# Order of TensorE's work in an attention step: weighted products and row sums behind head 2's scores and the second maxima tile

## What was changed

In all units but the last, `weighted` and `sums` of a step are issued after head 2's scores and the second (late) maxima tile instead of ahead of them; in the last unit only the previous unit's second `sums` moves. The use counts of the PSUM ring follow the new order, and ScalarE copies the row sums after the third exponential of a step instead of the second. ScalarE's copies of the outputs stay after the second exponential.

```diff
 def score_use(u, s, h):
-    return SUSES * u + HG * s + h + (1 if first or (s, h) > (SUM1 + 1, 1) else 0) + (1 if (s, h) > ((SUM0_LAST + 1, 3) if is_last(u) else (SUM0 + 1, 1)) else 0)
+    return SUSES * u + HG * s + h + (1 if first or (s, h) > (SUM1 + 1, 2) else 0) + (1 if (s, h) > ((SUM0_LAST + 1, 3) if is_last(u) else (SUM0 + 1, 2)) else 0)
...
 def sum_use(u, h):
-    return SUSES * u + (HG * (SUM0_LAST + 1) + 5 if is_last(u) else HG * (SUM0 + 1) + 3) if h == 0 else SUSES * (u + 1) + (0 if is_last(u) else HG * (SUM1 + 1) + 2)
+    return SUSES * u + (HG * (SUM0_LAST + 1) + 5 if is_last(u) else HG * (SUM0 + 1) + 4) if h == 0 else SUSES * (u + 1) + (0 if is_last(u) else HG * (SUM1 + 1) + 3)
...
-                        if h == 1 and s == SUM1 + 1 and exists(u - 1):
+                        if h == 2 and s == SUM1 + 1 and exists(u - 1):
                             sums(u - 1, 1)
-                        if (s, h) == ((SUM0_LAST + 1, 3) if is_last(u) else (SUM0 + 1, 1)):
+                        if (s, h) == ((SUM0_LAST + 1, 3) if is_last(u) else (SUM0 + 1, 2)):
                             sums(u, 0)
...
                     next_scores(0)
                     maxima(early)
                     next_scores(1)
-                    if not is_last(u):
-                        weighted(u, r, turn, s)
-                    if s == SUM1 and exists(u - 1):
-                        sums(u - 1, (r - 1) % RING, 1)
-                    if s == SUM0 and not is_last(u):
-                        sums(u, r, 0)
                     next_scores(2)
                     if s == ROWS and exists(u + 1):
                         mx.transpose_rows(pe, u + 1, (r + 1) % RING, ident)
                     maxima(late)
+                    if not is_last(u):
+                        weighted(u, r, turn, s)
+                        if s == SUM0:
+                            sums(u, r, 0)
+                    if s == SUM1 and exists(u - 1):
+                        sums(u - 1, (r - 1) % RING, 1)
                     next_scores(3)
```

## The program it belongs to

```python
x = hidden_state                                   # (4, 1024, 512), 16 heads of 32
n = layernorm(x)
q, k, v = split_head(n @ Wq.T + bq), split_head(n @ Wk.T + bk), split_head(n @ Wv.T + bv)
probs = softmax(einsum('bhqd,bhkd->bhqk', q, k) / sqrt(32))
a = merge_heads(einsum('bhqk,bhkd->bhqd', probs, v)) @ Wo.T + bo
x = x + layernorm(a)
# feed-forward: dense (512, 512) plus a top-2 mixture of 8 low-rank experts of rank 16
x = x + layernorm(ffn(layernorm(x)))
```

## The kernel as it stood

| what | before |
|---|---|
| time, median of 3 runs | 1446.53 us (1443.48 to 1451.23) |
| the profiled execution | 1434.49 us, span 1432.7 us |
| busy shares of the span | PE 97%, PEld 61%, DVE 69%, ACT 56%, POOL 66% |
| 350 to 1100 us (attention) | PE 744.67 of 750 us, DVE 556.88, ACT 534.41, POOL 708.85; granted clock 1.00 |
| one exponential, mean (L1030) | 598 ns, x960 |
| one matmul record of weighted (L1139), mean | 608 ns, x2048 |
| weighted products of steps that follow one another begin at | 703.40, 706.47, 712.62, 716.55, 719.62, 722.70 us |
| row sums (L1163) lie between the last two steps named at | 713.50 us, 1.04 us long |

### Its profile

The page is one execution under the profiler, slowest core; times in us unless marked ns, Lnnn a source line. Parts: engine busy times, 40 slices in busy tenths (PEclk is TensorE's granted clock), DMA queues, the critical chain, the costliest instruction groups (busy, mean ns, idle before and its releaser), DMA issues.

```text
span 1432.7 us, 23731 instructions
## 1 busy us (share of the span) xinstructions
PE 1383.9 (97%) x7088; PEld 867.3 (61%) x7088; DVE 994.0 (69%) x1598; ACT 796.3 (56%) x1444; POOL 951.2 (66%) x440
## 2 busy tenths in 40 slices
PE   6999999989999999999999999999999999999995
PEld 5887888864455544545445545554454368888884
DVE  5444334677777777777777777777775978888783
ACT  5323222115677776777677767777677744444442
POOL 0000000005899999999999999999999158888873
PEclk9999999999999999999999999999999999999998
DMA  7477544638477768768768767776876125444431
GB/s 285 156 193 269 178 176 148 185 139 186 96 174 166 162 150 184 166 148 185 158 150 179 169 153 176 167 159 152 185 191 143 40 80 137 122 130 131 122 101 38
DMA packets 124967, 222.95 MB, mean 156 GB/s; under 512 B 16196, under 2 KB 67012, under 8 KB 117188
## 3 DMA queue, kind: packets, MB, share of 16 engines
q1 hardware_dynamic: 116232, 158.79, 39.3%
q0 software_dynamic: 8640, 62.92, 21.6%
HBM read 98.92 MB, written 59.24 MB: 110 GB/s over the span
## 4 chain that ended last, share of the span: by engine, by line
PE 68%; DMA 3%; DVE 3%; issue 1%; ACT 1%; POOL 1%; SPq 0%; POOLq 0%; DVEq 0%; ACTq 0%
PE a_s L1127 18%; PE a_o L1139 17%; PE m_pm L612 15%; PE a_s L77 9%; PE a_o L77 4%; PE m_pm L77 3%; PE a_s L1163 2%; DMA m_q<-m_c_lo 1%; DVE a_acc_p L1079 1%; PE m_pm L1652 1%; DVE m_nmax L627 1%; DMA a_acc_p<-a_probs 1%; PE m_pm L1127 1%; DMA den_d<-a_den 1%; ACT a_probs L1030 0%
## 5 line engine op out<-in xcount | busy, mean ns | idle before, releaser
L627 DVE TENSOR_REDUCE m_nmax<-m_pm 128x1 f32<-128x1024 f32 x512 | 602.7, 1218 | 187.9 <-PE m_pm L612 185.8
L1030 ACT ACTIVATE a_probs<-a_s 128x512 f32<-128x512 f32 x960 | 525.1, 598 | 200.0 <-PE a_s L1127 179.8
L1127 PE MATMUL a_s<-m_q,m_k 98*128 98x512 f32 x960 | 369.2, 425 | 6.6 <-DVE a_ones L1113 4.3
L1127 PEld LDWEIGHTS a_s<-m_q,m_k 98*128 98x128 f32 x960 | 181.0, 189 | 244.2 <-ACT a_probs L1030 176.3
L612 PE MATMUL m_pm<-m_k,m_q 96*128 96x512 f32 x1024 | 325.4, 400 | 3.4 <-DVE m_nmax L627 3.4
L945 POOL TENSOR_TENSOR a_acc_b<-a_acc_b,a_probs 128x2048 f32<-128x2048 f32 x60 | 283.2, 4721 | 3.2 <-ACT a_probs L1030 0.5
L1139 PE MATMUL a_o<-a_probs,a_vs 128*32 128x512 f32 x2048 | 277.2, 608 | 3.6 <-ACT a_probs L1030 2.7
L612 PEld LDWEIGHTS m_pm<-m_k,m_q 96*128 96x128 f32 x1024 | 191.4, 190 | 44.9 <-DVE m_nmax L627 8.0
L945 POOL TENSOR_TENSOR a_acc_p<-a_probs 128x2048 f32<-128x2048 f32 x30 | 139.3, 4644 | 109.7 <-ACT a_probs L1030 109.7
L241 POOL TENSOR_TENSOR q_rstd<-q_veps,q_mhalf 128x4 f32<-128x4 f32 x8 | 8.1, 1013 | 227.9 <-DVE q_veps L316 227.9
L945 POOL TENSOR_TENSOR a_acc_b<-a_probs 128x2048 f32<-128x2048 f32 x30 | 147.2, 4907 | 3.4 <-ACT a_probs L1030 3.4
(11 more groups left out here) (139 smaller groups left out, 1965.1 us busy)
## 6 DMA issues: line engine op xcount, KB each, us to landing
a_acc_p<-a_probs POOLq DMA_DIRECT2D x60, 1024.0 KB, 8.5
qk_hi<-q_o_hi SPq DMA_DIRECT2D x64, 256.0 KB, 2.4
qk_lo<-q_o_lo SPq DMA_DIRECT2D x64, 256.0 KB, 2.5
m_q<-qk_hi SPq DMA_DIRECT2D x32, 512.0 KB, 6.6
m_k<-qk_hi SPq DMA_DIRECT2D x32, 512.0 KB, 10.2
v_d<-q_o_v SPq DMA_DIRECT2D x32, 256.0 KB, 2.3
m_q<-qk_lo SPq DMA_DIRECT2D x16, 512.0 KB, 8.7
m_k<-qk_lo SPq DMA_DIRECT2D x16, 512.0 KB, 5.4
```

Of the source, the lines that this page charges most:

```text
L627: self.nc.vector.tensor_reduce(self.nmax[:, r, m:m + 1], self.pm[:, m % 2], AX.X, ALU.max, negate=True).then_inc(self.taken[m % 2], 1)
L1030: nc.scalar.activation(probs[:, (ESTEPS * r + s) % SLOTS, h], score_bank(u, s, h), ACT.Exp, scale=SCALE).then_inc(s_taken, 1)
L1127: nc.tensor.matmul(score_bank(u, s, h), mx.k[r][0:STACK, h, kt * P:(kt + 1) * P], mx.q[r][0:STACK, h, half * QH:(half + 1) * QH], start=Tr ...
```

## Expected

The prediction took TensorE to bound the attention stage at 3.07 us a steady step. Terms of 36, 18 and 7 us, the last partly hidden, made about 57 us: 1503 us, 8 times in 10 between 1468 and 1520.

## Timing with the edit

Slower: a run takes 3.1% more time than it did.

The kernel after the change takes 1488.3 us (median of 4 runs, 1485.58 to 1491.01) against 1445.01 us before (median of 4, 1438.98 to 1451.23). The ratio is 1.0313, with a 95% interval of 1.0284 to 1.0343: 43 us slower. The two profiled executions lie 51 us apart, since that of before, at 1434.49 us, was shorter than any of its four timed runs.

The account below looks back on a forecast made before the run.

Parts of the forecast that it names:

- its largest term: Steady attention steps: the loop grows from 3.07 to about 3.2 us, 0.15 more over 240 steps, 36 us.
- the case that steady steps cost nothing: If a bank comes free early enough in steady steps, only copy and transposition terms stay, near 1471 us.
- The step that failed: Steady steps: head 2's scores wait for the fourth exponential's bank, making the loop about 3.2 us, 0.15 more than 3.07.
- The mis-sized term: In the steady-step loop: weight load until its matmul, 0.24 us, ahead of head 2's scores.
- The outputs' copy: ScalarE's copy, after the second exponential, starts when weighted products end, delaying two exponentials TensorE awaits; 30 copies, 18 us.
- The transposition: It waits for the early tile's reduction, no longer hidden by weighted products: perhaps 0.5 us in 14 units, 7 us, partly hidden.
- The way to a faster kernel: 0.37 us weight-load idle is a true exponential wait, 0.1 us a step hidden, copies' delay absorbed: near 1425 us; faster 0.07.

## Afterwards

### Why the prediction was right in direction and range, and wrong in a step

The main cause of the slowdown is not in the steady steps (those with neither ScalarE's copy of the outputs, nor row sums, nor the transposition) but in two places of each unit, the steps with the copy and the step with the transposition. With the copy moved behind the third exponential and the old order in the transposing step, and the new order everywhere else, the kernel took 1450.5 us: 38 of the 43 us came back (ratio to before 1.0049 instead of 1.0313). By the two profiles the steps themselves account for 14 and 7 of these, and the back edges of the attention loop for 15: the half units across the three edges took together 20 us more than normal ones in the changed kernel, and 5 with both places mended.

Point by point:

- **Direction and size.** The prediction was 1503 us, slower, in a range of 1468 to 1520; measured were 1488.3. The sum of 57 us (its terms of 36, 18 and 7 make 61, of which it took part of the last as hidden) came near the measured 43 in part by luck: its largest term was not there, and the loop's back edge, a dearer transposition and the row sums took that place. For the case that steady steps cost nothing the prediction named 1471 us. That case held, and the kernel took 17 us more.
- **The step that failed: 0.15 us in each of 240 steady steps, 36 us.** The prediction said that head 2's scores would wait for the fourth exponential, and that the loop from one start of the weighted products to the next would take about 3.2 us (its terms add up to 3.25). The wait is there, but the loop takes 3.08, against 3.07 before: weighted products 1.00 (730.12 to 731.12), scores until their exponential 0.53, exponential 0.60, from its end to the start of the released weight load 0.05, weight load until its matmul about 0.10 (the load starts at 732.30, the matmul, by the end of its pair at 732.80 and the 0.40 us of a lone score matmul, at 732.40), and 0.81 until the next weighted products. The mis-sized term is the weight load, 0.24 in the prediction. In the kernel before a load did start 0.24 us ahead of its matmul, but while the matmul ahead was still running; that is the time it stood ready, not the time it needs. The Trainium skill, page "Advanced Engine Details and Errata", section "TensorE Details", says that a matmul can start before its weight load completes; the trace agrees, with a load of 0.19 us and a matmul some 0.10 us behind its start.
- **The outputs' copy: forecast 18 us, right.** The step takes 3.66 us instead of 3.07, 29 times, 17 us. With the copy one exponential later, and nothing else changed, it took 3.17 us, and the kernel 1468.1 us.
- **The transposition: forecast 7 us, too small.** TensorE waits 0.83 us for the reduction of the early tile and the two steps there take 0.84 us longer, 14 times, 12 us. The old order in this step alone took away 0.50 us of it, and the kernel took 1473.6 us.
- **Not foreseen: the loop's back edge, 16 us in the profiled execution.** The attention loop has three back edges there. Behind each TensorE stops in its first weighted products, 3.0 to 3.3 us in place of 0.3 to 0.8, and runs at about half the clock for some microseconds more (granted 0.56 from 551.8 to 559 us). The stop ends 2 to 3 us after a packet of instructions has landed, and with the accumulating DMA issued later, and TensorE's program untouched, it vanished at all three edges. That kernel took 1480 us, only 8 less than the changed one, as the late DMA made ScalarE wait 15.5 us for slots of exponentials. The Trainium skill, page "Runtime: NRT & Kernel Launch", section "Instruction fetch mechanics", says that a taken branch whose target is not in the present window forces a DMA fetch before execution goes on; the trace agrees in so far as a packet of 0.02 MB lands ahead of each resumption.
- **Not foreseen: 0.1 us in each step with row sums**, 3 us in all.
- **The way to a faster kernel** that the prediction named, that the weight loads' idle time ahead of the weighted products is a true wait for exponentials, was not there: that idle time is still 0.37 us in the new order, where the exponentials are long done.

What stays open: how the last 8 us of the kernel with both places mended are made up. By the lengths of its steps 3 us are left at the copies, 5 at the transpositions, 3 at the row sums and 2 in the steady steps, which is already more than 8, and its profiled execution, the slowest of seven, has a stop of 1.9 us and 11.9 us of waits for the accumulating DMAs besides. Which transfers the fetch stood behind was inferred from the order of issue and the effect of moving it, since the profile does not show when a fetch was asked for.

### What to carry to other kernels

Moving a block of one engine's work moves the deadline of everything another engine does in between: a copy that was harmless in front of the exponentials became a delay because it now had to wait for the moved products, with exponentials held up behind it. When pricing a new dependence loop, take each term as the delay from the release to the next start, not the lead with which a prefetched operation happened to stand ready. And look at loop edges: an engine that falls behind lets the others run ahead, and a bulk DMA that they issue earlier can stall it there, here most likely by landing in front of its instruction fetch.

### What the runs showed of the hardware that was not expected

- A stop of TensorE of 3.3 us was followed by a granted clock of 0.56 over the next 7 us, in which the eight matmuls of a weighted product took 1.94 instead of 1.06 us. From the weighted products at 547.95 to those two steps on, at 561.00, are 13.05 us, 6.9 more than two steady steps; 3.3 us of that are the stop, and most of the rest is the clock. Behind stops of 0.3 to 0.8 us, in the kernel before, the clock stayed at 1.00.
- The instruction packet behind a back edge came alone in the kernel before, 1.0 to 1.5 us after a packet of another instruction queue. In the changed kernel it came 4.5 to 5.0 us after that packet and landed with the last of the data traffic, when an accumulating DMA of 1 MB had been issued 5.7 us ahead of the weighted products there. At 3.5 to 4.0 us ahead the stop was at most 0.6 us, at 4.3 and 4.4 us it was 2.7 and 1.9 us.
